# Cross attention on one core: query maxima turned before they are split, K evicted ahead of two of three maxima, statistics and context tiles moved

### Which function is being tuned?

```python
kv_c = _ln(context) @ W_kvc + b_kvc                     # context: 16 x 750 x 512
k_c, v_c = jnp.split(kv_c, 2, axis=-1)
q_c = q_c.reshape(B, N, NH, hd).transpose(0, 2, 1, 3)   # B = 16, N = 224, NH = 16, hd = 32
k_c = k_c.reshape(B, S, NH, hd).transpose(0, 2, 1, 3)   # S = 750
v_c = v_c.reshape(B, S, NH, hd).transpose(0, 2, 1, 3)
c_attn_w = jax.nn.softmax(jnp.einsum('bhqd,bhsd->bhqs', q_c, k_c) * scale, axis=-1)
c_attn_out = jnp.einsum('bhqs,bhsd->bhqd', c_attn_w, v_c)
```

### What was edited?

- The joined maxima are turned unsplit, 8 columns (head, query tile) in place of 16; VectorE splits them behind the turn, reading PSUM: a cast and a subtraction into two tiles of 8 partitions. The two DMAs of a group now carry the high and the low row, each for both query tiles. The join is one reduction over pairs.
- Context tile 4 is filled in the step of head 14, with tile 3, in place of head 15; tile 5 is filled in the middle of head 15, ahead of the fourth turn, in place of its end. ScalarE's copy of tile 5 comes ahead of its last exponential of that step.
- VectorE normalizes and writes the low half of K behind the first of the three maxima of a step; before, it did both behind the third.
- The statistics of the six context tiles are taken at heads 1, 2, 3, 6, 7, 9, before 2 to 7; their aggregates at 3 and 9 (5 and 8), the inverse deviations at 4 and 9 (6 and 9), the negated means at 6 and 10 (7 and 10).

```diff
--- before.py
+++ after.py
@@ -1099,11 +1099,9 @@
         part = sb("part", [SN, 2, N])
         psum = sb("psum", [SN, HPG + 1, N])
         ones = sb("ones", [SN, HD])
-        parts = sb("parts", [QN, 2, 2, QT, HPG])
-        nmax = sb("nmax", [QN, 2, QT, HPG])
-
-        nsplit = sb("nsplit", [QN, 2, QT, 2, HPG], F32R)
-        mrow = sb("mrow", [QT * 2 * HPG, QN], F32R)
+        parts = sb("parts", [QN, 2, HPG, QT, 2])
+        nmax = sb("nmax", [QN, 2, HPG * QT])
+        mrow = [sb(f"mrow_{s}", [HPG * QT, QN], F32R) for s in "hl"]
         rb = sb("rb", [P, N])
         st = sb("st", [SN, ST, 6])
         turn = sb("turn", [1, 1])
@@ -1128,7 +1126,7 @@
         k_stacked = [sem(f"k_stacked{g}") for g in range(KC)]
         q_stacked = [sem(f"q_stacked{g}") for g in range(KC)]
         scored = [sem(f"scored{u}") for u in range(3)]
-        maxed, m_least, m_ps, m_h, m_l, m_row, m_in = (sem(s) for s in ("maxed", "m_least", "m_ps", "m_h", "m_l", "m_row", "m_in"))
+        maxed, m_least, m_ps, m_h, m_row, m_in = (sem(s) for s in ("maxed", "m_least", "m_ps", "m_h", "m_row", "m_in"))
         st_ps, exped, pre_summed, p_summed, constant = (sem(s) for s in ("st_ps", "exped", "pre_summed", "p_summed", "constant"))
         pv_done, sum_ps, inverted, o_done = (sem(s) for s in ("pv_done", "sum_ps", "inverted", "o_done"))
         o_out = [sem(f"o_out{i}") for i in range(2)]
@@ -1140,7 +1138,7 @@
 
         FILL = [[("k", 0, 0)], [("k", 0, 1)], [("k", 1, 0)], [("k", 1, 1)], [("k", 2, 0)], [("k", 2, 1)], [], [("v", 0)],
                 [("k", 3, 0)], [("v", 1)], [("k", 3, 1)], [("v", 2), ("c", 0)], [("v", 3), ("c", 1)], [("v", 4), ("c", 2)],
-                [("v", 5), ("c", 3)], [("c", 4), ("c", 5)]]
+                [("v", 5), ("c", 3), ("c", 4)], [("c", 5)]]
         ORDER = [f for step in FILL for f in step]
 
         FIRST = [("k", g, half) for g in range(KC) for half in range(2)] + [("v", t) for t in range(ST)]
@@ -1179,6 +1177,7 @@
             return {"v": v_done, "c": cT_l}[kind], o.n(ST, where[0] + 1)
 
         TURN_BANK = (0, 1, 1, 0)
+        STATS_AT = (1, 2, 3, 6, 7, 9)
 
         def latest(b, parity, count):
 
@@ -1194,12 +1193,12 @@
         def turns_before(fill):
 
             step = [h for h in range(NH) if fill in FILL[h]][0]
-            return (step + 1) // HPG if fill[0] == "c" else step // HPG
+            return (step + 1) // HPG if fill[0] == "c" and step < NH - 1 else step // HPG
 
         def turn_bank_free(b, g):
 
             step = HPG * g + HPG - 1
-            return latest(b, TURN_BANK[g], sum(len(FILL[h]) for h in range(step)) + len([f for f in FILL[step] if f[0] != "c"]))
+            return latest(b, TURN_BANK[g], sum(len(FILL[h]) for h in range(step)) + len([f for f in FILL[step] if f[0] != "c" or step == NH - 1]))
 
         def place(b, fill):
             if b.c >= 0:
@@ -1277,9 +1276,8 @@
 
 
                 sp.wait_ge(m_row, b.n(KC, g + 1))
-                for t in range(QT):
-                    sp.dma_start(qst[TERMS * HD:ROWS, g, :, t * QN:(t + 1) * QN].bitcast(F32),
-                                 mrow[2 * HPG * t:2 * HPG * (t + 1)].bitcast(F32)).then_inc(m_in, 16)
+                for s in range(2):
+                    sp.dma_start(qst[TERMS * HD + s:TERMS * HD + s + 1, g].bitcast(F32), mrow[s][:].bitcast(F32)).then_inc(m_in, 16)
 
             def load_pieces(some):
 
@@ -1361,11 +1359,10 @@
 
             def turn_maxima(b, g):
 
-                pe.wait_ge(m_l, b.n(KC, g + 1))
+                pe.wait_ge(m_least, b.n(KC, g + 1))
                 wait(pe, m_row, b.n(KC, g))
                 pe.wait_ge(*turn_bank_free(b, g))
-                pe.transpose((even_ps, odd_ps)[TURN_BANK[g]][0:QT * 2 * HPG, 0:QN], nsplit[:, g % 2].rearrange("p t s j -> p (t s j)").bitcast(F32),
-                             ident[0:QN, 0:QN]).then_inc(m_ps, 1)
+                pe.transpose((even_ps, odd_ps)[TURN_BANK[g]][0:HPG * QT, 0:QN], nmax[:, g % 2], ident[0:QN, 0:QN]).then_inc(m_ps, 1)
 
             def score(b, h, u):
 
@@ -1387,7 +1384,7 @@
                 if b.c == 0 and h == 0 and c == 0:
                     pe.wait_ge(constant, 2)
                 if j == 0 and c == 0:
-                    pe.wait_ge(m_in, b.n(16 * QT * KC, 16 * QT * (g + 1)))
+                    pe.wait_ge(m_in, b.n(32 * KC, 32 * (g + 1)))
                 wait(pe, exped, b.n(3 * NH, 3 * h + c - 1))
                 for m in range(2):
                     kt = 2 * c + m
@@ -1438,6 +1435,8 @@
                         score(a, 0, 0)
                     for f, o in fill_at(b, h, "kv"):
                         fill_(o, f, (1,))
+                    for f, o in fill_at(b, h, "c") if h == NH - 1 else ():
+                        fill_(o, f)
                     if h % HPG == HPG - 1 and att:
                         turn_maxima(b, h // HPG)
                     for o, l in late(b, h, att, prv):
@@ -1454,7 +1453,7 @@
                     for o, g in late_group(b, h - 1, att, prv):
                         if not whole(o, g * HPG):
                             sums(o, g)
-                    for f, o in fill_at(b, h, "c"):
+                    for f, o in fill_at(b, h, "c") if h < NH - 1 else ():
                         fill_(o, f)
 
             for t in range(ST):
@@ -1508,29 +1507,27 @@
                 g, j = h // HPG, h % HPG
                 dve.wait_ge(scored[u], b.n(NH, h + 1))
                 if u < QT:
-                    dve.tensor_reduce(parts[:, g % 2, 0, u, j:j + 1], sc_ps[u][0:QN, 0:SHALF[0]], AX_X, ALU.max, negate=True).then_inc(maxed, 1)
+                    dve.tensor_reduce(parts[:, g % 2, j, u, 0:1], sc_ps[u][0:QN, 0:SHALF[0]], AX_X, ALU.max, negate=True).then_inc(maxed, 1)
                 else:
-                    dve.tensor_reduce(parts[:, g % 2, 1, :, j], sc_ps[u][0:QN, 0:QT * SHALF[1]].rearrange("p (t k) -> p t k", t=QT), AX_X, ALU.max,
+                    dve.tensor_reduce(parts[:, g % 2, j, :, 1], sc_ps[u][0:QN, 0:QT * SHALF[1]].rearrange("p (t k) -> p t k", t=QT), AX_X, ALU.max,
                                       negate=True).then_inc(maxed, 1)
 
             def low_piece(i):
                 dve.wait_ge(w_h, i + 1)
                 dve.tensor_tensor(pieces[i][3], pieces[i][1], pieces[i][2].bitcast(F32), ALU.subtract).then_inc(w_l, 1)
 
+            def least(b, g):
+                dve.wait_ge(maxed, b.n(NH * 3, 3 * HPG * (g + 1)))
+                wait(dve, m_ps, b.n(KC, g - 1))
+                dve.tensor_reduce(nmax[:, g % 2], parts[:, g % 2].rearrange("p j t u -> p (j t) u"), AX_X, ALU.min).then_inc(m_least, 1)
+
             def split_maxima(b, g):
-                dve.wait_ge(maxed, b.n(NH * 3, 3 * HPG * (g + 1)))
-                dve.tensor_tensor(nmax[:, g % 2], parts[:, g % 2, 0], parts[:, g % 2, 1], ALU.min).then_inc(m_least, 1)
-                dve.wait_ge(m_least, b.n(KC, g + 1))
-                wait(dve, m_ps, b.n(KC, g - 1))
-                dve.tensor_copy(nsplit[:, g % 2, :, 0], nmax[:, g % 2]).then_inc(m_h, 1)
+                turned = (even_ps, odd_ps)[TURN_BANK[g]][0:HPG * QT, 0:QN]
+                dve.wait_ge(m_ps, b.n(KC, g + 1))
+                wait(dve, m_in, b.n(32 * KC, 32 * g))
+                dve.tensor_copy(mrow[0][:], turned).then_inc(m_h, 1)
                 dve.wait_ge(m_h, b.n(KC, g + 1))
-                dve.tensor_tensor(nsplit[:, g % 2, :, 1], nmax[:, g % 2], nsplit[:, g % 2, :, 0].bitcast(F32),
-                                  ALU.subtract).then_inc(m_l, 1)
-
-            def copy_maxima(b, g):
-                dve.wait_ge(m_ps, b.n(KC, g + 1))
-                wait(dve, m_in, b.n(16 * QT * KC, 16 * QT * g))
-                dve.tensor_copy(mrow[:], (even_ps, odd_ps)[TURN_BANK[g]][0:QT * 2 * HPG, 0:QN]).then_inc(m_row, 1)
+                dve.tensor_tensor(mrow[1][:], turned, mrow[0][:].bitcast(F32), ALU.subtract).then_inc(m_row, 1)
 
             def invert(b, g):
                 dve.wait_ge(sum_ps, b.n(KC, g + 1))
@@ -1552,25 +1549,25 @@
                         if h == NH - 1 and nxt:
                             row_max(a, 0, u)
                         if u == 0 and h % HPG == HPG - 1 and att:
-                            copy_maxima(b, h // HPG)
+                            split_maxima(b, h // HPG)
+                        for o, g in late_group(b, h - 3, att, prv) if u == 0 else ():
+                            normalize(o, g)
+                        for f, o in fill_at(b, h, "kv") if u == 0 else ():
+                            low(o, f)
                     if h % HPG == HPG - 2 and att:
-                        split_maxima(b, h // HPG)
-                    for f, o in fill_at(b, h, "kv"):
-                        low(o, f)
+                        least(b, h // HPG)
                     for f, o in fill_at(b, h, "c"):
                         low(o, f)
                     for o, g in late_group(b, h - 2, att, prv):
                         invert(o, g)
-                    for o, g in late_group(b, h - 3, att, prv):
```

(21 more changed lines are left out.)

### What did one profiled run look like?

The page is one execution under the profiler, slowest core; times in us unless marked ns, Lnnn a source line. Parts: engine busy times, 40 slices in busy tenths (PEclk is TensorE's granted clock), DMA queues, the critical chain, the costliest instruction groups (busy, mean ns, idle before and its releaser), DMA issues. The chain is left out here.

```text
span 2759.3 us, 50076 instructions
## 1 busy us (share of the span) xinstructions
PE 2645.2 (96%) x18612; PEld 2160.3 (78%) x18612; DVE 1801.9 (65%) x3541; ACT 1135.1 (41%) x2187; POOL 1296.2 (47%) x1447
## 2 busy tenths in 40 slices
PE   8999999999789999999999999999889999999997
PEld 6688888888578878888888888887568888888886
DVE  6677777777637777777777777777754444444431
ACT  4344454444435555555555555554532112112110
POOL 2344535444415776677666667667810220220211
PEclk9999999999889999999999999999789999999999
DMA  8454454545343443344434434433431111111110
GB/s 224 125 132 119 126 134 113 129 115 149 97 129 98 105 111 103 101 114 113 111 100 118 113 100 117 113 82 101 119 113 35 43 46 35 42 46 35 42 42 23
DMA packets 170001, 269.87 MB, mean 98 GB/s; under 512 B 30080, under 2 KB 83840, under 8 KB 169744
## 3 DMA queue, kind: packets, MB, share of 16 engines
q1 hardware_dynamic: 166688, 259.33, 34.6%
q0 software_dynamic: 3072, 7.34, 0.8%
HBM read 111.11 MB, written 36.77 MB: 54 GB/s over the span
## 5 line engine op out<-in xcount | busy, mean ns | idle before, releaser
L1633 ACT ACTIVATE cross_prT<-cross_tr_ps 125x448 f32<-125x448 f32 x768 | 406.9, 544 | 308.3 <-PE cross_tr_ps L1394 296.6
L1511 DVE TENSOR_REDUCE cross_parts<-cross_sc_ps 112x1 f32<-112x500 f32 x512 | 338.5, 670 | 203.3 <-PE cross_sc_ps L1380 201.8
L1680 POOL TENSOR_TENSOR cross_part<-cross_prT 125x448 f32<-125x448 f32 x252 | 291.0, 1155 | 140.6 <-ACT cross_prT L1633 81.7
L1017 POOL TENSOR_TENSOR self_psum<-self_prT 112x224 f32<-112x224 f32 x256 | 173.6, 678 | 350.5 <-ACT self_prT L907 341.0
L1394 PE MATMUL cross_tr_ps<-cross_qst,cross_kst 98*125 98x224 f32 x1536 | 312.3, 289 | 13.8 <-ACT cross_prT L1633 11.9
L1394 PEld LDWEIGHTS cross_tr_ps<-cross_qst,cross_kst 98*125 98x125 f32 x1536 | 255.2, 190 | 80.2 <-ACT cross_prT L1633 38.0
L1682 POOL TENSOR_TENSOR cross_part<-cross_part,cross_prT 125x448 f32<-125x448 f32 x252 | 292.1, 1159 | 19.8
L2077 ACT ACTIVATE mlp_hv<-mlp_h_ps,mlp_b 128x512 f32<-128x512 f32 x112 | 77.1, 689 | 520.0 <-PE mlp_h_ps L73 505.9
L1380 PE MATMUL cross_sc_ps<-cross_kst,cross_qst 96*112 96x500 f32 (+1 forms) x1024 | 269.1, 342 | 4.3 <-DVE cross_parts L1511 2.6
L1994 DVE CAST mlp_hT_h<-mlp_hv 128x512 fp32r<-128x512 f32 x112 | 54.5, 486 | 318.6 <-ACT mlp_hv L2077 318.6
L907 ACT ACTIVATE self_prT<-self_st_ps 112x448 f32<-112x448 f32 x256 | 139.3, 544 | 211.2 <-PE self_st_ps L487 211.0
(11 more groups left out here) (275 smaller groups left out, 6836.7 us busy)
## 6 DMA issues: line engine op xcount, KB each, us to landing
cross_kst<-cross_nat_h SPq DMA_DIRECT2D x512, 93.8 KB, 2.2
cross_c_in<-in_context SPq DMA_DIRECT2D x96, 250.0 KB
cross_kst<-cross_nat_l SPq DMA_DIRECT2D x256, 93.8 KB, 2.2
cross_qst<-qc SPq DMA_DIRECT2D x192, 112.0 KB, 2.4
self_kst<-self_nat_h SPq DMA_DIRECT2D x128, 112.0 KB, 2.3
self_qst<-self_natq_h SPq DMA_DIRECT2D x128, 112.0 KB, 3.0
self_x_in<-in_x SPq DMA_DIRECT2D x16, 448.0 KB, 3.7
self_kst<-self_nat_l SPq DMA_DIRECT2D x64, 112.0 KB, 2.3
```

The lines of the kernel that those rows point to most:

```text
L1017: pool.tensor_tensor(psum[:, j], prT[:, j, 0], prT[:, j, 1], ALU.add).then_inc(p_summed, 1)
L1511: dve.tensor_reduce(parts[:, g % 2, 0, u, j:j + 1], sc_ps[u][0:QN, 0:SHALF[0]], AX_X, ALU.max, negate=True).then_inc(maxed, 1)
L1633: act.activation(prT[:, slot(h), 2 * c:2 * c + 2], bank(h, c)[0:SN, 0:2 * N].rearrange("p (k t) -> p k t", k=2), ACT.Exp).then_inc(exped, 1)
L1680: pool.tensor_tensor(part[:], prT[:, j, 0:2], prT[:, j, 2:4], ALU.add).then_inc(pre_summed, 1)
```

### What were the times without the change?

| what | value |
|---|---|
| time, median of 3 | 2763.5 us (2762.81 to 2764.26) |
| the profiled execution, its span | 2761.28 us, 2759.3 us |
| mean granted TensorE clock | 0.978 |
| busy over the span | PE 2645.2 us (96%), DVE 1801.9 (65%), POOL 1296.2 (47%), ACT 1135.1 (41%) |
| VectorE, 900 to 1700 us: join of the maxima (L1522), cast (L1525), subtraction (L1527) | 43 of each, mean 545, 416 and 554 ns |
| VectorE, there: copy of the turned maxima (L1533) | 263 ns (odd bank), 257 ns (even bank) |
| ScalarE, there: high half of a context tile (L1609) | 580 ns (odd bank), 579 ns (even bank) |

### Did it help?

Change in run time: -0.45%.

The changed kernel takes 2750.8 us, median of 5 (2749.3 to 2753.7), against 2763.5 us: 12.7 us less, a ratio of 0.9955 with a 95% interval of 0.9942 to 0.9968. Its profiled execution has a span of 2748.9 us (before 2759.3) at the same mean granted clock, 0.978.

The account below looks back on a forecast made before the run. TensorE was taken to set the pace, its matmuls covering 97.4 of 100 us. 10.4 (K) + 5.9 (normalization) - 4 (fourth turn), about 12 us off 2763.5, gave 2751.5 us, 80% between 2744 and 2761.

Parts of the forecast that it names:

- K's first half: TensorE's wait for VectorE's low half of the last context tile in its bank: 10.4 us in 14 pieces, all counted as gone.
- the wait for an exponential: TensorE's waits for ScalarE's exponentials: all 11.9 us were to remain, as ScalarE has the same work with one copy moved.
- The 4 us allowed for the fourth turn: Fourth turn waits until context tile 4 has left the even bank: a loss of 0.3 us in each of 14 batches.
- the normalization behind the first maximum would save 5.9 us: P times V's wait for the normalization, 0.4 us each in 14 pieces, 5.9 us in all, was to vanish.
- K's low half ahead of two maxima would change nothing: K's eviction by VectorE ahead of the second and third maximum was to change nothing for TensorE.
- TensorE waits 2.6 us for maxima in all: Reason given why K's eviction ahead of two maxima changes nothing: TensorE's waits for maxima total 2.6 us.
- the way to a slower kernel, 18 us: VectorE falls behind in reciprocal heads, scores wait: 0.15 us per K step, 2769.5 us; chance of slower by over 0.2%: 0.06.
- work taken from VectorE to be worth nothing: In steady cross attention TensorE sets the pace, so work taken from VectorE, busy 79.6 of 100 us, gains nothing by itself.
- two small operations less in each group of four heads: VectorE loses two small operations per unit of four heads, of a 0.42 to 0.55 us kind, off the path.

### Why the prediction came so close, and which of its steps failed

The time was forecast at 2751.5 us and measured at 2750.8. The sum behind it was right in one large term only, and that the total came out was luck: two parts of the change that the forecast put at nothing were large and cancelled. Moving the statistics of the context tiles gained 0.61 us a steady batch (run together with the unsplit turn, which alone was worth nothing), and K's low half ahead of two maxima cost 0.68 us. A steady batch is the time from one batch's wait for an exponential in head 5 to the next batch's, at full clock; the change took it from 74.11 to 73.11 us.

**The main cause is the move of the context tiles.** Done alone on the kernel before, it took the time from 2763.1 to 2751.7 us, and a steady batch from 74.11 to 73.23 us, 0.88 of the 1.00 us that the whole change gives. K's first half no longer waits 0.74 us a batch for VectorE's low half of tile 4 in the even bank, as forecast (10.4 us). Two things came beside it: the wait for an exponential of 0.36 us a batch went too (11.9 us of such waits became 6.7), where the forecast had all of it remain, and tile 5, now in the middle of head 15, waits 0.29 us a batch (4.1 us) until VectorE has read tile 3 out of the odd bank.

**The 4 us allowed for the fourth turn fell on another instruction.** The forecast had the turn wait for tile 4 in the even bank. TensorE's waits show none for it in the steady part; the 4.1 us are those of tile 5. The size was right by luck, the place was wrong.

**That the normalization behind the first maximum would save 5.9 us failed.** The wait of P times V for it did vanish, but VectorE works without a gap from the reciprocal in head 4 through head 5, so 0.38 us of normalization moved forward pushed the other maxima back, and TensorE waited for those. With K's low half and the normalization both put back, the kernel took 2737.0 us, with K's alone 2737.4 us; a steady batch differs by 0.19 us, which would be 2.7 us in 14 batches and not 5.9.

**That K's low half ahead of two maxima would change nothing failed most.** With it alone put back the kernel took 2737.4 us, 13.4 us less than the changed kernel. The forecast read "TensorE waits 2.6 us for maxima in all" as slack; the price was named as the way to a slower kernel, 18 us, by 0.15 us in each of eight steps of a batch. It came at one place of the batch, as 0.68 us; the 13.4 us hold also what the clock adds (below). The timeline of VectorE in the changed kernel, heads 4 and 5 (L1510 are the maxima, L1503 K's low half, L1541 the normalization):

```profile
1053.35 0.65 DVE L1510 TENSOR_REDUCE cross_parts<-cross_sc_ps 112x1 f32<-112x500 f32 x1
1054.95 0.61 DVE L1503 SCALAR_TENSOR_TENSOR cross_nat_l<-cross_even_ps,cross_bkv,cross_nat_h 128x376 fp32r<-128x376 f32 x1 [0.95 <-ACT cross_nat_h L1613]
...
1056.65 1.55 DVE L1535 RECIPROCAL cross_rb<-cross_or_ps 128x224 f32<-128x224 f32 x1
1058.11 0.61 DVE L1510 TENSOR_REDUCE cross_parts<-cross_sc_ps 112x1 f32<-112x500 f32 x1
1058.64 0.38 DVE L1541 TENSOR_TENSOR cross_ou<-cross_or_ps,cross_rb 128x224 f32<-128x224 f32 x1
1058.93 0.60 DVE L1503 SCALAR_TENSOR_TENSOR cross_nat_l<-cross_odd_ps,cross_bkv,cross_nat_h 128x374 fp32r<-128x374 f32 x1
1059.45 0.67 DVE L1510 TENSOR_REDUCE cross_parts<-cross_sc_ps 112x1 f32<-112x500 f32 x1
```

and with K's low half behind the third maximum:

```profile
1051.06 0.68 DVE L1510 TENSOR_REDUCE cross_parts<-cross_sc_ps 112x1 f32<-112x500 f32 x1 [0.82 <-PE cross_sc_ps L1377]
...
1052.76 1.55 DVE L1535 RECIPROCAL cross_rb<-cross_or_ps 128x224 f32<-128x224 f32 x1
1054.22 0.61 DVE L1510 TENSOR_REDUCE cross_parts<-cross_sc_ps 112x1 f32<-112x500 f32 x1
1054.75 0.37 DVE L1541 TENSOR_TENSOR cross_ou<-cross_or_ps,cross_rb 128x224 f32<-128x224 f32 x1
1055.04 0.67 DVE L1510 TENSOR_REDUCE cross_parts<-cross_sc_ps 112x1 f32<-112x500 f32 x1
```

Counted from the exponential wait that marks the batch on TensorE (at 1058.81 us in the first, at 1055.07 in the second), the reciprocal starts 0.15 us later with K early, because VectorE idled 0.95 us for ScalarE's copy of K in head 4; and the second maximum of head 5 starts 0.67 us later (0.64 us behind the mark, against 0.03 ahead of it), the other 0.52 us being K's low half in front of it. A steady batch differs by 0.68 us.

**The statistics were left out of the sum, and they are the second cause.** The forecast held work taken from VectorE to be worth nothing, as TensorE sets the pace and VectorE was busy for 79.6 of 100 us. That holds for the unsplit turn. The forecast counted two small operations less in each group of four heads; it is one less (join, cast, subtraction and copy took 1.8 us in the mean, join, cast and subtraction now take 0.7). With K's low half behind the third maximum, the kernel took 2737.6 us with the maxima split before the turn and 2737.4 us without. That work is worth nothing does not hold for heads 4 and 5, where from the reciprocal on VectorE has no gap. The change moved one set of statistics, 0.64 us, out from between the reciprocal and the maxima, where it stood before:

```profile
1056.27 0.64 DVE L1475 BATCH_NORM_STATS2 cross_st<-cross_c_in 125x6 f32<-125x512 f32 x1
1056.82 1.24 DVE L1511 TENSOR_REDUCE cross_parts<-cross_sc_ps 112x1 f32<-112x500 f32 x2
```

With the statistics alone put back the kernel took 2773.6 us, 22.8 us more.

The steps per steady batch at full clock, each between two kernels that ran:

| step | batch, us | time, us |
|---|---|---|
| before | 74.11 | 2763.1 |
| + tiles moved | 73.23 | 2751.7 |
| + statistics moved, turn unsplit | 72.62 | 2737.0 |
| + normalization early | 72.43 | 2737.4 |
| + K's low half early (the whole change) | 73.11 | 2750.8 |

The steps have these sizes in this order: taken out of the whole change, the tiles cost 6.1 us and the statistics 22.8 us, against 11.5 and 14.7 us in the table.

**The clock enlarged two of the steps.** 0.6 us a batch for the statistics is 8 us in 13 batches, yet from the first mark to the last the profiled execution with them put back takes 21.3 us more than that of the changed kernel (975.4 against 954.1 us). The rest lies in the batches in which TensorE's clock fell: it fell to 0.50 (1.2 GHz) around the start of P times V in head 5, at the stall, in 11 of 13 batches, and these took 1.3 to 1.8 us more each. In the changed kernel it fell in 2 of 13 batches (1.7 us each). The whole spans differ by 19.0 us, as the stretches ahead of the first mark and behind the last differ by 2.2 us the other way; the 22.8 us are between medians, and which executions had more falls no trace shows. With K's low half put back it fell in none of the 13, so that of K's 13.4 us about 9 are the 0.68 us a batch and about 3 the two falls. Likewise it fell in 4 of 13 with the tiles alone moved, and in none with the statistics moved and the turn unsplit as well.

The clock fell in a head in which TensorE idles for a maximum or for the normalization, 0.42 to 0.70 us at a time. The Trainium skill (TensorE: Matmul & The Clock Gate, A second HAM failure mode: psum-queue depth-cycling) describes another kernel, in bf16, whose short idle times between groups of matmuls, as it goes through the PSUM banks, make the clock swing between its two levels; these traces agree, with single idle times of at most 0.70 us in that head. The stall alone does not decide, though: with the tiles alone moved, the same stall stood in every batch, 2.48 us from the wait for the exponential to P times V, and the clock fell in the first 4 of 13 and in none of the later ones. What else decides is open.

Putting the tiles back cost only 6.1 us (2756.9 us) against 11.5 us in the other direction, though the steady batch changed by 0.88 us both ways: in the profiled executions the clock fell in one batch instead of two, and the stretches ahead of the first mark and behind the last were 3.2 and 1.4 us shorter, for a reason that is open.

### What carries over to other kernels?

An engine that is busy three quarters of the time can still have a stretch without a gap, and there an operation put ahead of what the pacing engine waits for can cost its whole length in every round, as the statistics did (0.6 us a batch for 0.64 us). Before an in-order engine's work is reordered, follow its timeline through the heads with its longest operation (here a 1.55 us reciprocal), and see what the moved operation itself waits for: K's low half waited for another engine's copy. A wait that is removed is a gain only if the engine that was waited for has its next result ready too, so judge it by the time from mark to mark of a whole round, not by the wait's own row.

### What did the runs show that was not expected?

- A wait can hide in a busy row: three score matmuls that cover 0.62 us in one head cover 1.07 us in the next, with no idle time shown. Taking away a shown idle time of 0.44 us gave 0.68 us, taking away one of 0.42 us gave 0.19 us.
- TensorE's granted clock fell from 1.00 to 0.50 in a head in which no single idle time was longer than 0.70 us, and a batch in which it did took 1.3 to 1.8 us more.
- Joining the maxima took 0.545 us in the mean before (0.17 to 0.93), as the smaller of two tiles of 112x8, and 0.170 us (at most 0.171) as a reduction over pairs; none of it reached the end of the kernel.
